# An LSTM layer's eight pairs of batches written out as two streams, their stages taken in turn

**Profiler page.** One profiled execution on the slowest core, in us unless ns is written; L12 is line 12 of the kernel. 1 busy time (PEld: TensorE's weight loads), 2 busy tenths in 40 slices (PEclk: granted clock), 3 DMA queues, 4 the chain that ended last, 5 costly groups with the idle time before them and its releaser, 6 DMA issues. The chain is left out here.

```text
span 7628.1 us, 113557 instructions
## 1 busy us (share of the span) xinstructions
PE 5332.3 (70%) x33091; PEld 3818.8 (50%) x33091; DVE 4702.8 (62%) x29590; ACT 2291.0 (30%) x7310; POOL 17.9 (0%) x36
## 2 busy tenths in 40 slices
PE   5777666555555688869899940048966679966899
PEld 5656555555444344446566630025644247744676
DVE  7878888787887422249999999952135333342433
ACT  1222222222222233329699850001012023310333
POOL 0000000000000000000000000000000000000000
PEclk9999999999999988869999975579978879987799
DMA  0000000000000000010000000000001000000000
GB/s 35 2 2 2 2 2 2 1 1 1 1 1 1 18 0 0 0 48 5 4 5 5 5 1 0 0 7 1 1 6 40 1 11 0 0 8 12 0 0 22
DMA packets 23193, 47.92 MB, mean 6 GB/s; under 512 B 5673, under 2 KB 16322, under 8 KB 20930
## 3 DMA queue, kind: packets, MB, share of 16 engines
q1 hardware_dynamic: 22722, 42.40, 1.6%
HBM read 34.00 MB, written 8.39 MB: 6 GB/s over the span
## 5 line engine op out<-in xcount | busy, mean ns | idle before, releaser
L476 PE MATMUL h_M<-h_part,ones 128*128 128x2 f32 x1024 | 300.3, 363 | 575.9 <-DVE h_jd L384 575.9
L1746 DVE SCALAR_TENSOR_TENSOR f_ACC<-f_yp,f_CG,f_ACC 128x128 f32<-128x128 f32 x1024 | 288.2, 344 | 461.8 <-DVEq L1744 461.8
L476 PEld LDWEIGHTS h_M<-h_part,ones 128*128 128x128 f32 x1024 | 256.3, 311 | 619.6 <-DVE h_jd L384 619.6
L1691 PEld LDWEIGHTS f_yp<-f_W,f_hs 128*128 128x128 f32 x4096 | 490.0, 192 | 92.5 <-issue 91.8
L1625 PE MATMUL f_hp<-f_rows,f_W 128*128 128x512 f32 x1024 | 531.5, 601 | 5.1 <-ACT U L1635 3.1
L819 ACT ACTIVATE e_XD<-e_X,e_scal 128x60 f32<-128x60 f32 x2048 | 527.6, 333 | 17.5 <-DVEq L683 15.7
L1722 ACT ACTIVATE f_hs<-f_hp,f_b 128x512 f32<-128x512 f32 x512 | 347.6, 685 | 539.9 <-ACTq L1721 538.5
L471 PEld LDWEIGHTS h_ax<-h_XM,h_parts 128*128 128x128 bf16 x11520 | 508.8, 116 | 0.0
L1681 PE MATMUL f_hp<-f_XT,f_W 128*128 x1024 | 484.1, 600 | 33.0 <-PEq L1975 33.0
L1691 PE MATMUL f_yp<-f_W,f_hs 128*128 128x128 f32 x4096 | 493.5, 275 | 0.0
L436 ACT ACTIVATE h_VW<-h_v,h_s 128x8 f32<-128x8 f32 (+3 forms) x512 | 154.8, 302 | 1043.9 <-DVE h_s L388 1043.9
(11 more groups left out here) (681 smaller groups left out, 11729.6 us busy)
## 6 DMA issues: line engine op xcount, KB each, us to landing
f_S<-in_f_W SPq DMA_DIRECT2D x64, 128.0 KB, 2.3
X<-in_x SPq DMA_DIRECT2D x1, 4096.0 KB, 16.5
f_W<-in_f_W SPq DMA_DIRECT2D x2, 2048.0 KB
spill<-f_xts SPq DMA_DIRECT2D x16, 256.0 KB, 2.0
f_rows<-spill SPq DMA_DIRECT2D x16, 256.0 KB, 2.6
f_W<-in_f_W SPq DMA_DIRECT2D x4, 1024.0 KB
out<-X SPq DMA_DIRECT2D x1, 4096.0 KB, 11.1
h_A<-in_adj SPq DMA_DIRECT2D x1, 1024.0 KB, 5.7
```

The source lines that it names most:

```text
L476: nc.tensor.matmul(dots, C.ones[:, :], part[:, 2:4], start=True, stop=True).then_inc(dots_out, 1)
L1691: ins = nc.tensor.matmul(yp[:, u % 2, k, :], hs[:, u % 2, c, k * P:(k + 1) * P], W2[:, u * UC + c, :], start=(c == 0), stop=(c == UC - 1))
L1746: ins = V_.scalar_tensor_tensor(ACC[:, k, :], yp[:, u % 2, k, :], CG[:, k * E + e:k * E + e + 1], ACC[:, k, :], ALU.mult, ALU.add)
```

**Starting point.**

| | before |
|---|---|
| median of 3 runs | 7630.39 us (7629.35 to 7633.64) |
| profiled execution, its own time | 7630.28 us |
| span of the profiled execution | 7628.1 us |
| TensorE busy over the span | 5332.3 us, 70% |
| VectorE busy over the span | 4702.8 us, 62% |
| ScalarE busy over the span | 2291.0 us, 30% |

**Task.**

```python
def _L0_gnn_ref(x, adj, Wg0, bg0, Wg1, bg1, Wih, Whh, bih, bhh):
    h = relu(einsum('ts,bsh->bth', adj, x @ Wg0 + bg0))
    h = relu(einsum('ts,bsh->bth', adj, h @ Wg1 + bg1))
    for p in range(1, 5):
        nw = Tv // p
        wins = h[:, :nw * p, :].reshape(Bv * nw, p, Hd)
        last = _lstm_last(Wih[p - 1], Whh[p - 1], bih[p - 1], bhh[p - 1], wins)
        h = h.at[:, arange(nw) * p + (p - 1), :].set(last.reshape(Bv, nw, Hd))
    return h
x = x + _L0_gnn_ref(_layernorm(x), adj, ...)
```

**Change tried.** The loops go. The four pairs of pairs are written out in code: `order` lists, for each `i`, every stage for stream 0 and then for stream 1, and each engine follows this one list. Each stream has its own copy of every buffer and one PSUM tensor of four banks (`PG[st]`). Semaphores count up through the whole block, and waits name the absolute count. A step's input product follows a wait for ScalarE's reading of the step before from the same banks, and its recurrent product a wait for the hidden state. The normalization of a pair's rows stands behind the first bias add of the pair two before it in the same stream; the first two are at the start. TensorE waits for the residual adds of a stream's pair before it writes W0's product of the stream's next pair.

```diff
-        PAB = ctx.enter_context(nc.psum_tensor(f"{name}_PAB", [P, 4, S], F32))
...
-        PG = ctx.enter_context(nc.psum_tensor(f"{name}_PG", [P, 4, S], F32))
+        XG = [sb(f"XG{st}", [P, 2 * GT, D]) for st in range(2)]
...
+        HH, CC, tc, ig = ([sb(f"{k}{st}", [P, S]) for st in range(2)] for k in ("HH", "CC", "tc", "ig"))
+        gt = [sb(f"gt{st}", [P, 4, S]) for st in range(2)]
+        PG = [ctx.enter_context(nc.psum_tensor(f"{name}_PG{st}", [P, 4, S], F32)) for st in range(2)]
...
-        banks = (PG, PAB)
...
+        stages = ["ax", "h1", "y", "h2"] + steps + ["out"]
+        order = [(2 * i + st, st, stage) for i in range(B // 4) for stage in stages for st in range(2)]
+        gate_order = lambda t: (0, 2, 3) if t == 0 else (1, 0, 2, 3)
...
-                with dve.Fori(0, B // 2) as i:
-                    done = Count()
-                    normalize(nc, dve, ch, done, XG, X, mean, rstd, i * 2 * GT, 2 * GT).then_inc(xg_full, 1)
...
+                done, gated = Count(), Count()
...
+                def rows(pair):
+                    normalize(nc, dve, ch, done, XG[pair % 2], X, mean, rstd, pair * 2 * GT, 2 * GT).then_inc(xg_full, 1)
...
+                rows(0)
+                rows(1)
+                for pair, st, stage in order:
+                    if stage == "y":
+                        for bb in range(2):
+                            dve.wait_ge(y_out, 2 * pair + bb + 1)
...
+                                             b1[:, :].unsqueeze(1).broadcast_to([P, NB, D]), ALU.add).then_inc(y1_in, 1)
+                        if pair + 2 < B // 2:
+                            rows(pair + 2)
...
+                    elif stage == "out":
+                        for bb in range(2):
+                            dve.wait_ge(out_out, 2 * pair + bb + 1)
+                            at = (2 * pair + bb) * GT
+                            xs = X[:, at:at + GT, :].rearrange("p a b -> p (a b)")
+                            V_.tensor_tensor(xs, xs, PG[st][:, 2 + bb, :], ALU.add).then_inc(x_added, 1)
...
                         if t:
-                            dve.wait_ge(gates_full, 1)
-                            dve.sem_inc(gates_full, -1)
-                            V_.tensor_tensor(CC[:, 0:n], CC[:, 0:n], gt[:, 1, 0:n], ALU.mult).then_inc(ch, 1)
-                            dve.wait_ge(ch, done.next())
-                        dve.wait_ge(gates_full, 1)
-                        dve.sem_inc(gates_full, -1)
+                            dve.wait_ge(gates_in, gated.next())
...
-                            V_.tensor_tensor(ig[:, 0:n], gt[:, 0, 0:n], gt[:, 2, 0:n], ALU.mult).then_inc(ch, 1)
-                            dve.wait_ge(ch, done.next())
-                            V_.tensor_tensor(CC[:, 0:n], CC[:, 0:n], ig[:, 0:n], ALU.add).then_inc(cell_full, 1)
+                            V_.tensor_tensor(ig[st][:, 0:n], g[:, 0, 0:n], g[:, 2, 0:n], ALU.mult).then_inc(ch, 1)
+                            dve.wait_ge(ch, kept)
+                            dve.wait_ge(ch, done.next())
+                            V_.tensor_tensor(cc, cc, ig[st][:, 0:n], ALU.add).then_inc(cell_in, 1)
...
+                        dve.wait_ge(tanh_in, turn_at[pair, stage] + 1)
...
-                    for h in range(2):
-                        dve.wait_ge(out_made, 1)
-                        dve.sem_inc(out_made, -1)
...
-                        V_.tensor_tensor(xs, xs, PA[:, h, :], ALU.add).then_inc(ch, 1)
-                        dve.wait_ge(ch, done.next())
...
-                    dve.sem_inc(x_done, 1)
...
+                        V_.tensor_tensor(dst, o, c_new, ALU.mult).then_inc(hid_in, 1)
...
-                with pe.Fori(0, B // 2) as i:
-                    pe.wait_ge(xg_full, 1)
-                    pe.sem_inc(xg_full, -1)
-                    pe.wait_ge(x_done, 1)
-                    pe.sem_inc(x_done, -1)
...
+                for pair, st, stage in order:
+                    bank = PG[st]
+                    if stage == "ax":
+                        pe.wait_ge(xg_full, pair + 1)
...
+                                ins = nc.tensor.matmul(bank[:, bb, :], XG[st][:, bb * GT + s, :], AT[:, s, :], start=(s == 0), stop=(s == NB - 1))
+                            ins.then_inc(ax_out, 1)
+                    elif stage == "h1":
+                        if pair >= 2:
+                            pe.wait_ge(x_added, 2 * (pair - 1))
+                        for bb in range(2):
...
+                            nc.tensor.matmul(bank[:, 2 + bb, :], W0[:, :], G[st][:, bb, :], start=True, stop=False)
...
+                        pe.wait_ge(hid_in, before[st] + 1)
...
+                                ins = nc.tensor.transpose(bank[:, 2 + bb, s * P:(s + 1) * P], HL[st][:, bb, s * P:(s + 1) * P], C.ident[:, :])
...
+                        p, t, n, bb = stage
+                        if stage == steps[0]:
+                            pe.wait_ge(hl_in, 2 * pair + 2)
+                        elif t == 0:
+                            pe.wait_ge(hid_in, before[st] + 1)
+                        if t:
+                            pe.wait_ge(gates_in, read_at[pair, (p, t - 1, n, bb)])
+                        x = windows(st, p, t, bb)
+                        for gi in gate_order(t):
+                            out = bank[:, gi, 0:n]
...
-                                ins.then_inc(gates_made, 1)
...
-                        if t == 0:
-                            input_part(p, t, n, bb)
-                        else:
-                            for gi in (1, 0, 2, 3):
-                                nc.tensor.matmul(banks[t % 2][:, gi, 0:n], Whh[:, p - 1, gi * D:(gi + 1) * D], HH[:, 0:n],
-                                                 start=False, stop=True).then_inc(gates_made, 1)
-                        if t + 1 < p:
-                            input_part(p, t + 1, n, bb)
...
+                                ins.then_inc(gates_out, 1)
+                        if t:
+                            pe.wait_ge(hid_in, before[st] + 1)
+                            for gi in gate_order(t):
+                                nc.tensor.matmul(bank[:, gi, 0:n], Whh[:, p - 1, gi * D:(gi + 1) * D], HH[st][:, 0:n],
+                                                 start=False, stop=True).then_inc(gates_out, 1)
+                        before[st] = turn_at[pair, stage]
...
-                with act.Fori(0, B // 2) as i:
+                for pair, st, stage in order:
+                    bank = PG[st]
...
+                    if stage in steps:
+                        p, t, n, bb = stage
+                        for k, gi in enumerate(gate_order(t)):
+                            act.wait_ge(gates_out, gates_at[pair, stage] + k + 1)
                             col = (p - 1) * 4 + gi
-                            ins = nc.scalar.activation(gt[:, gi, 0:n], banks[t % 2][:, gi, 0:n], TANH if gi == 2 else SIG, bias=bih[:, col:col + 1])
...
+                            if gi != 0:
+                                ins.then_inc(gates_in, 1)
+                        act.wait_ge(cell_in, turn_at[pair, stage] + 1)
+                        nc.scalar.activation(tc[st][:, 0:n], CC[st][:, 0:n], TANH).then_inc(tanh_in, 1)
```

More of the change, by code:

```diff
@@ L2171, in _ @@
                 for s in range(NB):
-                    ins = nc.tensor.matmul(PA[0:1, 0, :], C.ones[:, 0:1], AT[:, s, :], start=(s == 0), stop=(s == NB - 1))
+                    ins = nc.tensor.matmul(PG[0][0:1, 0, :], C.ones[:, 0:1], AT[:, s, :], start=(s == 0), stop=(s == NB - 1))
                 ins.then_inc(ch, 1)
@@ L2237, in _ @@
                         if t == p - 1:
[L2238 removed]
+                            dst = windows(st, p, p - 1, bb)
                             if bb is None:
[L2240 to L2247 removed]
@@ new lines, in _ @@
+                before = {}
+                for pair, st, stage in order:
[3 more added lines that the diff above has]
+                        for bb in range(2):
+                            for s in range(NB):
+                                ins = nc.tensor.matmul(bank[:, bb, :], XG[st][:, bb * GT + s, :], AT[:, s, :], start=(s == 0), stop=(s == NB - 1))
[3 more added lines that the diff above has]
+                            pe.wait_ge(x_added, 2 * (pair - 1))
+                        for bb in range(2):
+                            pe.wait_ge(g_in, 2 * pair + bb + 1)
+                            nc.tensor.matmul(bank[:, 2 + bb, :], W0[:, :], G[st][:, bb, :], start=True, stop=False)
+                            nc.tensor.matmul(bank[:, 2 + bb, :], b0[:, :], rsum[:, :], start=False, stop=True).then_inc(h1_out, 1)
+                    elif stage == "y":
+                        for bb in range(2):
+                            pe.wait_ge(h1_in, 2 * pair + bb + 1)
+                            for s in range(NB):
+                                ins = nc.tensor.matmul(bank[:, bb, s * P:(s + 1) * P], H1[st][:, bb, s * P:(s + 1) * P], W1[:, :], start=True, stop=True)
```

(16 more changed lines are left out.)

135 lines of the change are left out of this document (44 added, 91 removed).

**Forecast.** Bound: a chain of hand-overs with TensorE doing most work. Normalization 2.8, work 563.3, uncovered tails 13.2, low-clock first product 1.9, last add 0.9 make 582.1 us against 763.7; so 7449 us, range 7428 to 7492.

**Effect.** Change in run time: -2.4%.

| | before | after |
|---|---|---|
| median | 7631.52 us (4 runs, 7629.35 to 7633.64) | 7448.51 us (4 runs, 7446.97 to 7456.92) |
| ratio | | 0.9762, 95% interval 0.9746 to 0.9779 |
| profiled execution, its span | 7630.28, 7628.1 us | 7456.92, 7455.2 us |
| the stage, first normalization to last residual add | 763.7 us | 577.7 us |
| behind the stage | 4316.8 us | 4329.7 us |

The medians differ by 183.0 us; predicted were 181.4 (7630.4 to 7449). In the two profiled executions the stage is 186.0 us shorter, 4.4 more than the 181.6 of the sum, and what comes after it is 12.9 us longer.

What follows compares the result with a forecast made beforehand.

Steps and rivals of the forecast that it cites:

- The order of turns as cover: TensorE does the other stream's turn during each step's tail of 2.3 to 3.25 us, hiding nearly all of it.
- The sum of the stage: Edited stage, first normalization to last residual add: 582.1 us against 763.7, 181.6 us less.
- Uncovered tails: Four places per two pairs where the other stream's turn is too short: 3.3 us, four times, 13.2 us.
- (a): Window 1 and first step of window 2: ScalarE's turn of 2.97 us outlasts TensorE's 2.60 and 2.70; 2.0 us uncovered.
- (d): Output: tail of 2.63 us against 1.94 us of covering transposes; 0.7 us uncovered per two pairs.
- Output transposes: TensorE's transposes at the end of each pair, counted at 1.94 us a pair in the full-clock sum.
- What it gains or loses the kernel gains or loses: The edited stage runs alone on the chip, so its 181.6 us saving passes whole to the kernel.
- The costs taken as nothing: Later input product, moved normalization, wait for residual adds: hidden; written-out code: 0 to 1.9 us, taken as 0.
- Rival 1: TensorE's clock keeps falling, busy time stays 621.9 us: 57 us more, 7506 us; chance 0.08.
- Rival 2: ScalarE's order makes 12 turns without recurrence per two pairs wait a 2.5 us tail: 7556 us; chance 0.07.
- Rival 3: Streams run one after the other, all tails open, 33 us a pair: slower, 7694 us; chance 0.02.
- Rival 4: Nothing moves, since the streams' order ends up as today's chain: 7630 us; chance 0.03.

Runs made afterwards that it cites:

- Run 1: Changed kernel, still written out, but each pair done to its end before the next: 7637.59 us, ratio 0.9997 to the kernel before.
- run 2: Changed kernel with three of four sets looped, decrements at each wait, input product behind the hidden-state wait: 7450.27 us, ratio 0.9759.
- run 4: Changed kernel with the one-row bias product given 128 rows, 127 of them zero: 7435.96 us, ratio 0.9737.
- run 3: Changed kernel with the hidden-state wait moved ahead of the input product, replacing the wait for the gates: 7452.91 us, ratio 0.9758.
- run 8: Changed kernel without bias products, later window-3 and window-4 positions packed by VectorE, next first product between output transposes: 7349.06 us, ratio 0.9628.

**Why the prediction was right.**

**The order of turns as cover: right.** Run 1 has everything but the order and gains nothing; run 2 has the order without the written-out code and gains all. TensorE's share of 98.5%, no gap of 4.17 us, and first steps with 0.15 us at most are what the prediction named as signs.

**The sum of the stage: 582.1 against 577.7, but from errors of both signs,** so that the number came out so near is in part luck. At the full clock the stage is 560.9 us (table above), where the prediction's terms, without the 1.9 for the first product, make 580.2. The terms that were too large, for four sets:

- *Uncovered tails, 13.2 us:* 4 x (0.15 + 1.34) = 6.0 were there, 7.2 less. Of (a), 2.0 us a set, nothing is left: "each can only shorten a hand-over, and I count none" was wrong for the decrements, since (a) was worked out from hand-overs of the earlier trace rows that contain them. Run 2, which has them, shows 0.63 for (a). In (d), 1.34 stands against 0.7, because the covering transposes are themselves half as long as assumed (1.04 against 1.94).
- *Output transposes, 1.94 a pair:* at the full clock 1.04 and 0.93, 7.6 us less. In the earlier trace rows they take about twice as long as here, behind a gap of 2.63 us and at a clock of 0.50 (second line below); the prediction called its sum one at the full clock and allowed for this in the low end of its range only.
- *W1, 2.15 a pair:* 3.57 a set in run 4 at the full clock, 2.9 us less. That row was at the full clock (first line below), but held more than the work: the matmuls start 0.11 us apart, except that the second follows the first after 0.21 and the next product the last after 0.36.
- *Both adjacency products, 6.94 a pair:* 13.74 for two, 1.1 us less.

The kernel before, in the stretches of W1 and of the output transposes of the earlier trace rows, and in the one behind the gap of 2.80 us that the rivals below need:

```profile
3040.85:3043.00 2.15, 2.06 (x17) 1.90 (x17) 0.69 (x1) 0.60 (x1) 0.00 (x0) 1.00 0.00 0
3117.32:3119.26 1.94, 1.94 (x8) 1.54 (x8) 0.69 (x1) 0.00 (x0) 0.00 (x0) 0.50 0.00 0
3096.70:3100.00 3.30, 3.30 (x9) 2.31 (x8) 0.73 (x2) 1.73 (x4) 0.00 (x0) 0.50 0.00 0
```

Together 18.8 of the 19.3 us that were missing; the rest is in small terms, such as 2.2 us from the normalization to the first matmul where the sum has 2.8. In the other direction went *the clock*: counted at 1.9 us for the first product, but 34.1 / 2 = 17 us in the profiled execution. The prediction assumed that a busy TensorE holds the full clock; the bias products broke that (run 4).

**"What it gains or loses the kernel gains or loses": wrong by 12.9 us in the profiled execution,** and by 3 in the medians (186 against 183). The 3 us are smaller than the run-to-run changes of the later stretches.

**The costs taken as nothing held.** The input product behind the reading of the gates: run 3 shows that even a worse place costs nothing. The moved normalization and the wait for the residual adds: no idle time stands before any adjacency product but the stage's first, or before W0. Written-out code: run 2 against the changed kernel shows no cost of it. The prediction found no row for the loading of code; the DMA view has one, packets of the kind "instruction", 3 in the stage before (0.03 MB) and 19 after (0.25 MB), and TensorE has no idle time that they would explain.

**The rivals.** Rival 1 (the clock keeps falling) is refuted in its size, 0.97 against 0.86. One reading that the prediction set against it was wrong: window-4 work behind the gap of 2.80 us ran at full pace, but not at the full clock, which is 0.50 there (third line above). These products with a step of 4 start 453 ns apart at either level, so their pace doesn't tell the clock, and behind that gap it did fall.

The rule behind rival 1, of the Trainium skill, TensorE: Matmul & The Clock Gate, section "A second HAM failure mode: psum-queue depth-cycling", ties swings of the clock, in a bf16 kernel, to small idle times between groups that change banks. The runs go the other way: 2737 to 2757 changes banks at every turn at 1.00; the looped kernel has more of such gaps (0.66, 0.19, 1.85 us a set) and in its one trace less low time (10.7 us) than the changed stage in any of four (20.5 to 34.1 us); and run 4 takes the low time away and leaves the gaps.

Rival 2 (ScalarE's order) would show 2.5 us before every first step; there is 0.15 before one in a set. Rival 3 needed the tails in the open, as run 1 has them; and even there TensorE is idle for 131 us (769.00 - 638.05) and not for the rival's 264, since the own input product of a recurrent step (3.6 us) runs within its tail, so that 0.6 us of it are in the open where the rival counted 2.8 and 2.63. Rival 4 is refuted by the order of groups on TensorE's timeline.

**What to carry to other kernels.**

Where an engine that does most of the work waits for a tail of hand-overs at each step, a second independent stream, taken in turn on every engine, can hide the whole tail once its turn is as long as the tail; whether it was written out or looped mattered little here (8 us of 575, most of it in the hand-overs). Take the durations of a sum from rows at the full clock, and ask of each group in the old trace which clock it ran at, by the clock's own column and not by the pace: the transposes behind a gap took 1.94 us there and 1.04 after the change, while other products show nothing of the lower level. When an engine has become full, look at its groups for forms that are slow by themselves: here products with one row and operands with a step, with the moved output transposes, were worth 99 us more (7448.5 to 7349.1).

**What the runs showed of the hardware beyond this.**

- Where float32 products with one row stand in turn with products of 128 rows (512 columns each), a group of two takes 1.04 us, and 0.86 where all have 128 rows, at the same granted clock of 1.00. Behind eight such groups the clock fell to its lower level in most sets, with TensorE busy all the time (0.59 in 2576 to 2583), and with 128 rows it did not (1.00 in the same place). Whether the rows or the stretched pace of those groups bring the clock down was not separated, nor why it fell in some sets only.
- The moving operand's step made the matmuls longer: 3.6 us for eight input products at a step of 3 or 4, for 340 columns as for 256, against 2.29 and 1.72 with positions side by side (run 8).
- At a step of 4 (256 columns) they start 453 ns apart at a granted clock of 0.50 as at 1.00; at a step of 3 (340 columns) 567 against 453 ns, and without a step (512 columns, adjacency product) 853 against 429 (kernel before).
- A wait that is followed by a decrement takes about 0.1 us longer to hand over (0.14 and 0.13 against 0.02 and 0.04).
